# Six product banks, finer waits, last tiles left out, and GpSimd transfers paced by the expert pairs

## The edit

- ORDER is a new list. The stages of ScalarE in the recurrent layer are cut finer (H, J, U beside I, A1, AP), so that pieces of E stand between them.
- GpSimd gets two tables, PAIRS_BY and PRODUCTS_BY, one number for every second indirect transfer. Before such a transfer it waits until ScalarE has finished that many expert pairs (eo_sb) and TensorE has issued that many products of the recurrent layer (proj_ps).
- The products of the recurrent layer go through six banks of PSUM (6, 7, 0 to 3) in place of eight; banks 4 and 5 are left to logits, ranks, biases and the sums of the output projection. TensorE's waits at the head of a stage are split by bank.
- The last tile of every expert list is not computed, stored or gathered: the last pair of each of the 9 lists has one tile.
- The clears of the row buffers of groups 2 and 3 are issued before the lifted up-weights are stored, not behind them.

```diff
-ORDER = [("N", (0, 0), None), ("P", 0, 0, 0), ("N", (0, 1), None), ("P", 0, 1, 0), ("R", 0, 0), ("L", 0, 1),
...
+ORDER = [("N", (0, 0), None), ("N", (0, 1), None), ("R", 0, 0), ("L", 0, 1), ("P", 0, 0, 0), ("P", 0, 1, 0),
...
+PAIRS_BY = {("P", 0, 0, 0): (0, 0, 0, 0, 0, 0, 0, 0, 0, 0, 0, 0, 0, 0, 0, 0),
+            ("P", 0, 1, 0): (0, 0, 0, 0, 0, 0, 1, 2, 3, 5, 6, 7, 8, 10, 11, 12),
+            ("G", 0, 0, 0, 4): (22, 22, 24, 25, 26, 27, 28, 30, 31, 32, 33, 34, 36, 37, 38, 39),
+            ("P", 0, 2, 0): (40, 42, 43, 44, 46, 46, 46, 46, 46, 46, 46, 46, 46, 46, 46, 46),
+            ("G", 0, 1, 0, 4): (46, 46, 46, 46, 46, 46, 47, 49, 51, 52, 54, 54, 54, 54, 55, 57),
...
+            ("G", 1, 2, 0, 4): (167, 169, 170, 171, 172, 173, 175, 176, 177, 178, 179, 181, 182, 183, 184, 185),
+            ("G", 1, 3, 0, 3): (186, 186, 186, 188, 189, 190, 191, 193, 194, 195, 196, 198),
+            ("G", 1, 3, 3, 4): (198, 198, 198, 198)}
+PRODUCTS_BY = {...
+               ("P", 0, 2, 0): (0, 0, 0, 0, 0, 0, 0, 0, 2, 4, 7, 10, 12, 15, 18, 20),
...
+        turns_of = (6, 7, 0, 1, 2, 3)
...
+            waited = [0, 0]
+
+            def keep_behind(st, i):
+                if i % 2 == 0 and PAIRS_BY[st][i // 2] > waited[0]:
+                    waited[0] = PAIRS_BY[st][i // 2]
+                    pool.wait_ge(eo_sb, waited[0])
+                if i % 2 == 0 and PRODUCTS_BY[st][i // 2] > waited[1]:
+                    waited[1] = PRODUCTS_BY[st][i // 2]
+                    pool.wait_ge(proj_ps, waited[1])
...
+                        keep_behind(("P", f, g, half), j - first)
                         pool.indirect_dma_start(rows_in[slot], bass.IndirectOffsetOnAxis(IDX[:, g, j, 0:1], 0),
...
+                        keep_behind(("G", f, g, lo, hi), 2 * j - lo * T // 2 + k)
                         pool.indirect_dma_start(got[:, k, j, :], None, rows_out[SLOT[f, g, half]][0:rows, :],
...
+                def tiles_of(m, static):
+                    return 1 if static and m + lo == TILES[f, g, half] + E // 2 - 1 else 2
...
-                    pe.matmul(ps[(6 + k) % 8][:], WA[:, w, :], XT[:, blk * 512:(blk + 1) * 512],
+                    pe.matmul(ps[turns_of[k % 6]][:], WA[:, w, :], XT[:, blk * 512:(blk + 1) * 512],
```

More of the change, by code:

```diff
@@ L36 @@
 ROUND = 12582912.0
-ORDER = [("N", (0, 0), None), ("P", 0, 0, 0), ("N", (0, 1), None), ("P", 0, 1, 0), ("R", 0, 0), ("L", 0, 1),
[24 rows of a table removed]
-HALVED = ((1, 3),)
+ORDER = [("N", (0, 0), None), ("N", (0, 1), None), ("R", 0, 0), ("L", 0, 1), ("P", 0, 0, 0), ("P", 0, 1, 0),
[26 rows of a table added]
+HALVED = ((1, 3),)
+PAIRS_BY = {("P", 0, 0, 0): (0, 0, 0, 0, 0, 0, 0, 0, 0, 0, 0, 0, 0, 0, 0, 0),
[19 rows of a table added]
+PRODUCTS_BY = {("P", 0, 0, 0): (0, 0, 0, 0, 0, 0, 0, 0, 0, 0, 0, 0, 0, 0, 0, 0),
[17 rows of a table added]
 SLOT = {(f, g, 0): g for f in range(2) for g in range(G)}
@@ L94, in build @@
     biases = {}
-    routes, attended, projected = {}, {}, {}
+    routes, projected, pairs_before = {}, {}, {}
     psum_before = {}
@@ L112, in build @@
         routes[st] = seen.get("R", 0)
-        attended[st], projected[st] = seen.get("A", 0), seen.get("A3", 0)
+        projected[st] = seen.get("A3", 0)
+        pairs_before[st] = pairs if st[0] != "E" else pairs_at[st]
         kind_no[st] = seen.get(st[0], 0)
@@ L289, in _ @@
             sp.dma_start(X[:, 3, :, :], x_v[3]).then_inc(x_in[3], 16)
+            clear(2)
+            clear(3)
             for c in range(2):
@@ L293, in _ @@
                              raw_up[:, c * W:(c + 1) * W].rearrange("d (e h) -> d e h", h=H)).then_inc(up_put, 16)
-            clear(2)
-            clear(3)
             sp.wait_ge(up_put, up_parts)
@@ L410, in scatter @@
                     for j in part:
+                        keep_behind(("P", f, g, half), tiles + j - first)
                         pool.indirect_dma_start(rows_in[slot], bass.IndirectOffsetOnAxis(IDX[:, g, j, 1:2], 0),
@@ L415, in gather @@
                 half = lo * T // 4 // TILES[f, g, 0]
-                rows = (2 * TILES[f, g, half] + E) * P
+                rows = (2 * TILES[f, g, half] + E - 1) * P
                 for u in range(2):
@@ L461, in experts, with gelu, move_eo @@
                 pairs = hi - lo
-                def gelu(m, v):
+                def tiles_of(m, static):
+                    return 1 if static and m + lo == TILES[f, g, half] + E // 2 - 1 else 2
+                def gelu(m, v, tiles):
                     act.wait_ge(hid_ps, at + m + 1)
-                    act.activation(hidT[:, v, :], ps[2 + v][:], ACT.Gelu).then_inc(hid_sb, 1)
-                def move_eo(m, u, buf, q=None):
+                    act.activation(hidT[:, v, 0:tiles * 2 * P], ps[2 + v][:, 0:tiles * 2 * P], ACT.Gelu).then_inc(hid_sb, 1)
+                def move_eo(m, u, buf, tiles, q=None):
                     act.wait_ge(eo_ps, at + m + 1)
@@ L470, in move_eo @@
                         act.wait_ge(eo_out[u // 2], 16 * (at // SLOTS + q))
-                    for a in range(2):
+                    for a in range(tiles):
                         t = u % 2 * 2 + a
@@ L475, in move_eo, with store, move_xsT @@
                     ins.then_inc(eo_sb, 1)
-                def store(m, u):
+                def store(m, u, tiles=4):
                     act.wait_ge(eo_sb, at + m + 2)
-                    act.dma_start(rows_out[SLOT[f, g, half]][ds((m + lo) * 2 * P, 4 * P), :].rearrange("(q p) d -> p q d", p=P),
-                                  eo[:, u // 2, :, :]).then_inc(eo_out[u // 2], 16)
-                def move_xsT(m, v):
+                    act.dma_start(rows_out[SLOT[f, g, half]][ds((m + lo) * 2 * P, tiles * P), :].rearrange("(q p) d -> p q d", p=P),
+                                  eo[:, u // 2, 0:tiles, :]).then_inc(eo_out[u // 2], 16)
+                def move_xsT(m, v, tiles=2):
                     act.wait_ge(xsT_ps, at + m + 1)
-                    act.activation(xsT[:, v, :], ps[v][:, 0:256], ACT.Copy).then_inc(xsT_sb, 1)
+                    act.activation(xsT[:, v, 0:tiles * P], ps[v][:, 0:tiles * P], ACT.Copy).then_inc(xsT_sb, 1)
                 def step(m, u, q, static):
@@ L488, in step @@
                     if not static or m < pairs:
-                        gelu(m, u % 2)
+                        gelu(m, u % 2, tiles_of(m, static))
                     if u % 2 == 1 and (not static or m >= 3):
@@ L492, in step @@
                     if not static or m + 2 < pairs:
-                        move_xsT(m + 2, u % 2)
+                        move_xsT(m + 2, u % 2, tiles_of(m + 2, static))
                     if not static or m >= 1:
                         late = q + (w - 1) // SLOTS
-                        move_eo(m - 1, (u - 1) % SLOTS, (at + u - 1) // 2 % XBUFS, late if not static or late + at > 0 else None)
+                        move_eo(m - 1, (u - 1) % SLOTS, (at + u - 1) // 2 % XBUFS, tiles_of(m - 1, static), late if not static or late + at > 0 else None)
                 move_xsT(0, 0)
@@ L509, in experts @@
                     step(m, m, m // SLOTS, True)
-                store(pairs - 2, (pairs - 2) % SLOTS)
+                store(pairs - 2, (pairs - 2) % SLOTS, 2 + tiles_of(pairs - 1, True))
             def turn(n):
@@ L519, in product @@
                 act.wait_ge(proj_ps, 24 * n + k + 1)
-                return ps[(6 + k) % 8][:]
+                return ps[turns_of[k % 6]][:]
             def attention(n):
@@ L535, in attention, with gates @@
                 act.activation(tmp[2], tmp[0], ACT.Sqrt).then_inc(r_ready, 1)
-            def invert(n):
+            def gates(n):
                 for blk in range(4):
@@ L540, in invert @@
                     act.activation(qg[:, cols], product(n, 17 + 2 * blk), ACT.Silu).then_inc(proj_act, 1)
-                act.wait_ge(r_ready, n + 1)
-                act.activation(tmp[1], tmp[2], ACT.Sigmoid).then_inc(m_ready, 1)
+            def invert(n):
                 act.wait_ge(d_ready, n + 1)
@@ L546, in invert, with angle @@
                 act.activation(tmp[0], tmp[0], ACT.Exp, scale=-1.0).then_inc(inv_ready, 1)
-            def gate(n):
+            def angle(n):
+                act.wait_ge(r_ready, n + 1)
+                act.activation(tmp[1], tmp[2], ACT.Sigmoid).then_inc(m_ready, 1)
                 act.wait_ge(t_ready, n + 1)
@@ L571, in _ @@
             lift_router()
-            normed = 0
+            normed = {st[2]: kind_no[st] + 1 for st in ORDER if st[0] == "N"}
             for st in ORDER:
-                if st[0] == "N":
-                    normed += 1
                 if st[0] == "R":
@@ L584, in _ @@
                 if st[0] == "I":
+                    gates(kind_no[st])
+                if st[0] == "H":
                     invert(kind_no[st])
@@ L588, in _ @@
                 if st[0] == "T":
-                    normalize(normed, st[1])
+                    normalize(normed[st[1]], st[1])
                     turn(kind_no[st])
@@ L592, in _ @@
```

(98 more changed lines are left out.)

## The program it belongs to

```python
def _ffn(x, Wr, br, W1, b1, W2, b2):        # E = 16 experts, D = 128, H = 256
    probs = softmax(x @ Wr + br)
    w, idx = top_k(probs, 2)
    w = w / clip(sum(w), 1e-09)
    comb = zeros((T, E)).at[arange(T)[:, None], idx].add(w)
    h = gelu(einsum('td,edh->teh', x, W1) + b1)
    o = einsum('teh,eho->teo', h, W2) + b2
    return x + einsum('teo,te->to', o, comb)

def _attn(x, gamma, wq, wk, wv, wa, wg, wo):
    xn = rsqrt(sum(x * x) + EPS) * x * gamma * dim ** 0.5
    q, k, v, a, g = xn @ wq, xn @ wk, xn @ wv, xn @ wa, xn @ wg
    a = complex(*split(a, 2))
    a = sigmoid(abs(a)) * exp(1j * angle(a))
    y = scan over time of  s_t = a_t * s_(t-1) + k_t * v_t
    return (q * real(y) * silu(g)) @ wo

x = x + 0.5 * _ffn(layernorm(x), ...)
x = x + _attn(layernorm(x), ...)
x = x + 0.5 * _ffn(layernorm(x), ...)
```

## Baseline

| | before |
|---|---|
| median of 3 runs | 1187.42 us (1180.63 to 1261.72) |
| the profiled execution | 1174.61 us, span 1172.9 us |
| mean granted TensorE clock | 0.806 |
| busy: TensorE, weight loads | 738.6 us (63%), 617.2 us (53%) |
| busy: VectorE, ScalarE, GpSimd | 540.3, 538.2, 591.0 us |
| HBM traffic over the span | 142 GB/s |
| GpSimd's 512 indirect transfers | 33.72 MB, 9.8% of the 16 DMA engines' span |

### Profiler output for the unedited kernel

The page is one execution under the profiler, slowest core; times in us unless marked ns, Lnnn a source line. Parts: engine busy times, 40 slices in busy tenths (PEclk is TensorE's granted clock), DMA queues, the critical chain, the costliest instruction groups (busy, mean ns, idle before and its releaser), DMA issues.

```text
span 1172.9 us, 15990 instructions
## 1 busy us (share of the span) xinstructions
PE 738.6 (63%) x4490; PEld 617.2 (53%) x4491; DVE 540.3 (46%) x1304; ACT 538.2 (46%) x1088; POOL 591.0 (50%) x551
## 2 busy tenths in 40 slices
PE   5661596104987788866886786196782464916834
PEld 3331595104963688366854675154682464916733
DVE  7982103110076797868594784365783360010002
ACT  1110364003768675976478671178840242604422
POOL 2477303772058871788358865428417065170342
PEclk9995698556978889978998887588986695957957
DMA  9748285213831664146533764203652353826734
GB/s 327 257 146 274 80 248 161 62 50 107 244 94 44 185 188 133 43 126 186 159 92 82 218 190 131 63 19 97 201 173 61 90 151 96 239 65 170 213 102 155
DMA packets 191295, 167.74 MB, mean 143 GB/s; under 512 B 19120, under 2 KB 177776, under 8 KB 190576
## 3 DMA queue, kind: packets, MB, share of 16 engines
q1 hardware_dynamic: 122032, 106.83, 30.8%
q0 software_dynamic: 16384, 33.72, 9.8%
q10 hardware_dynamic: 52800, 26.22, 7.6%
HBM read 104.57 MB, written 62.10 MB: 142 GB/s over the span
## 4 chain that ended last, share of the span: by engine, by line
PE 40%; another core or an unknown queue 21%; ACT 13%; issue 10%; DVE 9%; DMA 3%; SPq 2%; POOL 0%; ACTq 0%; POOLq 0%; DVEq 0%
PE bank L713 14%; PE bank L730 13%; PE bank L788 5%; PE bank L703 3%; ACT eo L473 2%; PE bank L796 2%; DMA WUP<-up_weights 2%; DVE XL L892 1%; ACT hidT L465 1%; DVE stats L836 1%; PE bank L688 1%; PE bank L638 1%; SPq L268 1%; DVE S L1050 1%
## 5 line engine op out<-in xcount | busy, mean ns | idle before, releaser
L423 POOL DMA_INDIRECT got<-rows_out,IDX x256 | 268.6, 1049 | 401.4 <-issue 303.4
L730 PE MATMUL bank<-W,hidT 128*128 x1600 | 234.1, 294 | 188.0 <-issue 102.0
L730 PEld LDWEIGHTS bank<-W,hidT 128*128 128x128 f32 x1600 | 212.0, 207 | 202.5 <-issue 199.8
L713 PE MATMUL bank<-xsT,WUP 128*128 128x128 f32 x1600 | 250.4, 306 | 102.6 <-ACT xsT L484 56.3
L713 PEld LDWEIGHTS bank<-xsT,WUP 128*128 128x128 f32 x1600 | 228.0, 219 | 110.1 <-issue 105.9
L404 POOL DMA_INDIRECT rows_in<-XL,IDX x128 | 149.7, 1170 | 134.6 <-DVE IDX L962 96.5
L465 ACT ACTIVATE hidT<-bank 128x512 f32<-128x512 f32 x200 | 119.7, 598 | 206.7 <-remote 128.5
L473 ACT ACTIVATE eo<-bank,xs 128x128 f32<-128x128 f32 x400 | 125.2, 365 | 180.1 <-remote 104.0
L411 POOL DMA_INDIRECT rows_in<-XL,IDX x128 | 155.9, 1218 | 38.5 <-issue 35.7
L484 ACT ACTIVATE xsT<-bank 128x256 f32<-128x256 f32 x200 | 74.0, 379 | 100.1 <-PE bank L703 47.8
L985 DVE TENSOR_TENSOR X<-bank,X 128x512 f32<-128x512 f32 x32 | 21.5, 689 | 205.7 <-PE bank L688 199.4
(11 more groups left out here) (151 smaller groups left out, 868.2 us busy)
## 6 DMA issues: line engine op xcount, KB each, us to landing
WUP<-up_weights SPq DMA_DIRECT2D x400, 128.0 KB
xs<-rows_in SPq DMA_DIRECT2D x100, 258.0 KB
rows_out<-eo ACTq DMA_DIRECT2D x100, 256.0 KB
rows_in<-kv SPq DMA_DIRECT2D x16, 774.0 KB, 12.5
X<-in_L_attn_x SPq DMA_DIRECT2D x4, 1024.0 KB, 6.8
rows_in<-XL,IDX POOLq DMA_INDIRECT x256
got<-rows_out,IDX POOLq DMA_INDIRECT x256
out<-X SPq DMA_DIRECT2D x12, 256.0 KB
```

Source lines behind the costliest of these rows:

```text
L423: pool.indirect_dma_start(got[:, k, j, :], None, rows_out[SLOT[f, g, half]][0:rows, :], bass.IndirectOffsetOnAxis(IDX[:, g, j, k:k + 1], 0 ...
L713: ins = pe.matmul(ps[2 + u % 2][:, k * P:(k + 1) * P], WUP[:, u, a, c * P:(c + 1) * P], xsT[:, u % 2, a * P:(a + 1) * P], start=True, stop ...
L730: ins = pe.matmul(o, hidT[:, v, (2 * a + c) * P:(2 * a + c + 1) * P], W2[:, ds(e * H + c * D, D)], start=(c == 0), stop=(c == 1))
```

## Forecast, written ahead of the run

It took bursts of GpSimd's indirect transfers starving the expert pairs, not computing, to bound the kernel. 1187 - 246 (bursts) + 55 (slower pairs) + 30 (remaining bursts) - 10 (last tiles) = 1016 us; it predicted 1010, between 945 and 1100.

## On the chip

Faster: a run takes 15.1% less time than it did.

The kernel after takes 1005.89 us (median of 10 runs, 1000.32 to 1011.26); the kernel before, timed beside it, 1214.55 us (median of 10, 1180.63 to 1277.13). The ratio is 0.8492, 95% interval 0.8432 to 0.8553: 15% less time. The ratio compares the fast executions alone, about 1184 us for the kernel before; by the medians of all ten it is 0.828, because some of its executions fall into a slower state.

What follows compares the result with a forecast made beforehand.

Steps and rivals of the forecast that it cites:

- What bounds the kernel: Where GpSimd's transfers meet expert pairs, no computing bounds; 246 us (21% of the span) on unnamed releasers come from transfer bursts.
- The sum: Whole kernel: 1187 - 246 + 55 + 30 - 10 = 1016 us, with 1010 us predicted.
- dearer pairs beside the same transfers spread out: Expert pairs: some 200 transfers spread out cost 0.4 us more for each 1.5 transfers, 55 us given back.
- bursts that stay: GpSimd's transfers: where the tables hold one number for many transfers, bursts remain; 30 us allowed.
- The base: Time of the whole kernel before, from which the terms were taken: 1187 us.
- The last tiles: Expert lists: nine last tiles left out save 9 matmuls each at 0.12 us, 10 us together.
- Nothing for order, banks, clears and finer waits: PSUM banks, early clears of row buffers and TensorE's finer waits: the prediction gave them nothing.
- A higher clock: TensorE: a higher mean clock may give a little more beyond the summed 1016 us; no size given.
- The other side: Any transfer beside expert pairs starves TensorE, and GpSimd's gathers finish too late: about 1215 us; chance of over 2% slower 0.07.
- The step that failed: GpSimd's new waits: a brake letting two transfers go per pair done, so GpSimd stops soon when TensorE starves.
- a thin stream was cheap: Expert pairs on TensorE: beside 12 transfers in 20 us, 140 matmuls still run against 168 without, so thinner streams cost little.

## Review

### Why the prediction was right

**The main cause.** GpSimd's indirect transfers, issued back to back every 1.25 us for many in a row, left TensorE, ScalarE and VectorE standing; the new waits break these runs, and that is the whole gain. With the waits alone taken out of the new kernel it took 1220.2 us, against 1230.3 for the kernel before beside it and 1005.9 with them. With nothing but a pause ahead of each transfer, one every 1.51 us, the old kernel took 1003.6 us.

The kernel before shows how a run does its harm. Its transfers stood still for 32.67 us, then a run began in the middle of expert pairs; the timeline of its first transfer, and the stretches from there on:

```profile
1019.24 0.97 POOL L423 DMA_INDIRECT got<-rows_out,IDX  x1 [32.67 <-issue]
```

```profile
core 0: us, PE busy (x) PEld busy (x) DVE busy (x) ACT busy (x) POOL busy (x), PEclk, DMA share, GB/s
1019.00:1024.00 5.00, 5.00 (x47) 4.91 (x46) 0.00 (x0) 2.60 (x7) 3.83 (x4) 1.00 0.66 169
1024.00:1029.00 5.00, 1.98 (x17) 1.61 (x15) 0.00 (x0) 0.00 (x0) 3.79 (x4) 1.00 0.76 220
1029.00:1034.00 5.00, 0.00 (x0) 0.00 (x0) 1.39 (x2) 0.63 (x2) 3.78 (x5) 0.68 0.19 52
```

The first four transfers cost nothing (47 matmuls in 5 us), beside the next four 17 matmuls run, and then none. Counted in the traces as transfers less than 1.4 us from start to start, the longest runs of the kernel before have 48, 32 and 32 transfers, the longest of the kernel after 11. Single distances hardly changed: 357 of 511 were below 1.3 us, and 309 still are.

- **What bounds the kernel.** The prediction said that no engine's work bounds it where the change acts, and that 246 us of the chain, on releasers without a name, come from bursts that nearly stop the expert pairs. This held: the share fell to 90 us, the stretches with 16 transfers and 2 matmuls in 20 us are gone, and TensorE's busy time stayed (738.6 and 735.9 us).
- **The sum.** It took 246 us off for the bursts and gave back 55 us for dearer pairs beside the same transfers spread out, and 30 us for bursts that stay: 161 us net. The chain doesn't bear out the two terms given back. It still has 90 us without a name, where 30 were left for bursts, and its share on TensorE rose by 20 us (40% of 1172.9 to 49% of 998.8 us), where 55 were given for slower pairs. A chain is one path and not a sum of causes, but as far as it goes the near hit owes something to errors that cancel.
- **The base.** The sum gave 1016 us and the forecast 1010, 0.851 of the 1187.4 us that the kernel before was then known to take. That was the median of three runs; the ten runs beside the kernel after have 1214.6, between 1180.6 and 1277.1 us. So the new time was met within 5 us, and the saving was 209 us by these medians, where 177 were forecast. The measured ratio of 0.849 goes by a base of some 1184 us, near the one that the forecast had; by the medians it is 0.828.
- **The last tiles.** 10 us for 81 matmuls less at 0.12 us. The matmuls went (4490 to 4409); their time was not measured alone, and without the pacing nothing of it was to be seen.
- **Nothing for order, banks, clears and finer waits.** Right as far as it was tried: unpaced, the new kernel was 10 us below the median of the kernel before and 28 above its fastest run beside it (1192.3 us), so together with the last tiles they gave nothing that can be told from its scatter. With the waits in place the new kernel beat the old one by 14 us (1075 against 1089 us) when both were paced by tables from the same simple rule (two transfers for each 1.1 pairs or 3.3 products); this is small, across two sessions, and not taken apart. The new order with a mere pause was not run.
- **A higher clock.** The mean rose from 0.806 to 0.852 as the dead stretches went, the emptiest of them at 0.50. The kernel with the pause alone had 0.850. What the clock gave by itself no run shows; an up product took 306 ns on average before and 302 after.
- **The other side.** The strongest rival was that any transfer beside expert pairs starves them, and gathers would only come later. It falls: all 512 transfers are still there, and 11 of them stand beside 125 matmuls in 20 us.
- **The step that failed.** The prediction held that the tie to the pairs is what helps: a brake that stops GpSimd when TensorE starves. It does stop it (2.63 us at 186 us in the trace), but the tie isn't needed. A pause in time, blind to TensorE, gives the same 1003.6 us, and a tie with poorer tables gives less (1089 us in the old order, 1075 us in the new one). In the latter two numbers of the tables stand for 12 and for 20 transfers, and 32 run together again within 40 us, with TensorE standing for the last 20 us of them. With the searched tables, but waits at every eighth transfer only, the new kernel took 1109.7 us.
- **Why a thin stream was cheap in the trace before.** The prediction read 12 transfers beside 140 matmuls in one stretch of 20 us, and from it that a thinner stream costs little. The timeline has only nine transfers that begin there; the other three instructions of GpSimd are two copies and the end of an earlier transfer. Nor was the stream thin by chance: VectorE was busy for 19.5 of the 20 us, and seven of the nine transfers took 1.42 to 2.98 us in place of 0.95. They began 2.16 us apart on average. So the stretch couldn't show how close transfers may stand; the pause of 1.51 us did. The Trainium skill, SBUF — State Buffer, section SBUF: two separate sides, says that GpSimd and VectorE share a pair of ports, and that a VectorE operation with two inputs in SBUF holds it to its end against a GpSimd operation that reads SBUF. The transfer of 2.98 us, begun beside such an operation of 2.29 us, agrees with it, though no run here isolates it.

How steep the effect is, in the old kernel, by the distance from transfer to transfer: 1.25 us gave 1230 us, 1.34 us gave 1152 us, 1.51 us gave 1004 us.

What stays open is which part of the chip the transfers hold, and why it takes some five of them in a row. It isn't the bandwidth of the DMA engines, whose busy share was about 0.2 in the worst stretches and 0.8 in good ones. It isn't waiting for other engines alone either: in the burst of the kernel before, two transposes with no wait between them in the program began 2.1 us apart, each behind idle time that no releaser explains.

```profile
221.45 0.37 PE L703 MATMUL bank<-ident,xs 128*128 128x128 f32 x1 [1.72 <-issue]
...
223.55 0.37 PE L703 MATMUL bank<-ident,xs 128*128 128x128 f32 x1 [1.73 <-issue]
```

### What to carry to other kernels

When several engines stand still at once with idle time that no releaser explains, look at what GpSimd issues in that stretch: a long run of indirect transfers with nothing between them may be the cause even while the DMA engines are mostly idle. Try a pause ahead of each transfer before anything else; here two tiny operations of GpSimd, 0.26 us of delay, were worth as much as two searched tables and a new order. If transfers are paced by another engine's progress, count in the trace how many still follow each other without a break: the kernel with none longer than 11 took 1006 us, the one with a run of 32 took 1075, and the one that waited at every eighth transfer, with runs up to 16, took 1110.

### What the runs showed of the hardware

- Deep in an unbroken run of indirect transfers, dependent VectorE operations of 0.17 us followed each other after 1.4 us in place of 0.21; they still took 0.17 us each. In the kernel before, ScalarE stood for up to 22.5 us and TensorE for up to 33.3 us with no releaser to explain it. The Trainium skill, SBUF — State Buffer, section Who interferes with whom, says that TensorE and ScalarE never wait on anyone. For their ports to the memory that may hold; for what comes between their instructions the traces show otherwise, and the measurement decides.
- The harm comes with the length of a run: of transfers 1.25 us apart that began in the middle of expert pairs, 47 matmuls ran in 5 us beside the first four, 17 beside the next four, then none.
- A delay of 0.09 us from transfer to transfer took 78 us off the kernel, and 0.26 us took 226 us off.
- The 0.95 us of an indirect transfer in the trace isn't the moving of its data: from 220 to 240 us of the kernel before, 16 transfers cover 15.18 us, while the DMA engines were busy for 0.19 of the time. The Trainium skill, Perfetto Trace Analysis, section DMA Instruction — SWDGE (GPSIMD), says that this time ends when the descriptors are written; the low DMA share agrees.
